# Two FFN stages rearranged: layer-norm moments taken once, expert gates applied to results, weights loaded before gates, input added by TensorE

**Trace summary.** How to read it: one execution, slowest core, us unless ns; L and a number is a source line. 1 busy time by engine, 2 the same in 40 slices (tenths; PEclk the granted TensorE clock), 3 DMA queues, 4 the chain that set the end, 5 groups by cost and what they waited for, 6 DMA issues and landing times. The chain is left out here.

```text
span 1184.8 us, 25711 instructions
## 1 busy us (share of the span) xinstructions
PE 1053.6 (89%) x7981; PEld 849.6 (72%) x7981; DVE 894.0 (75%) x1768; ACT 734.1 (62%) x1367; POOL 671.6 (57%) x667
## 2 busy tenths in 40 slices
PE   6889999999999999999999998568974898999996
PEld 5678888888888888888888886345853666666664
DVE  5877887787787788788778774666756488899997
ACT  4556666666666666666666665544443777777774
POOL 4266676676676676667667666110320676676772
PEclk9999999999999999999999999798997899999998
DMA  5333534444353353443434330100001202221101
GB/s 117 68 75 75 117 72 100 98 89 96 78 114 81 67 122 73 89 109 77 102 83 103 83 76 4 47 1 1 1 1 39 80 13 65 80 69 53 53 1 36
DMA packets 57720, 80.18 MB, mean 68 GB/s; under 512 B 26515, under 2 KB 38734, under 8 KB 56654
## 3 DMA queue, kind: packets, MB, share of 16 engines
q1 hardware_dynamic: 55478, 79.17, 28.3%
q10 hardware_dynamic: 2208, 0.59, 0.3%
HBM read 19.63 MB, written 1.11 MB: 18 GB/s over the span
## 5 line engine op out<-in xcount | busy, mean ns | idle before, releaser
L596 POOL TENSOR_TENSOR probs_lo<-probs 128x512 f16<-128x512 f32 x384 | 393.8, 1043 | 248.5 <-ACT probs L439 247.3
L460 DVE TENSOR_REDUCE maxes<-bank_m 128x1 f32<-128x512 f32 x512 | 348.9, 689 | 82.6 <-PE bank_m L268 76.1
L439 ACT ACTIVATE probs<-bank_s 128x512 f32<-128x512 f32 x512 | 305.1, 600 | 86.8 <-PE bank_s L356 61.8
L1228 POOL TENSOR_TENSOR hidden_lo<-hidden,hidden_hi 128x512 fp32r<-128x512 f32 x111 | 173.5, 1585 | 92.5 <-ACT hidden_hi L1377 92.2
L349 PE MATMUL bank_s<-qa,ka 128*128 128x512 f32 x512 | 217.8, 425 | 3.0 <-DVE v_parts L507 2.5
L268 PE MATMUL bank_m<-ka,qa 128*128 128x512 f32 x512 | 211.1, 412 | 6.2 <-DMA ka<-tk_lo 3.9
L356 PE MATMUL bank_s<-qb,kb 65*128 65x512 f32 x512 | 205.6, 402 | 1.2 <-DMA qb<-negmax 1.2
L291 PE MATMUL bank_o<-v_now,probs 128*128 128x129 f16 x2048 | 200.6, 220 | 1.4 <-DVE probs_lo L536 1.3
L291 PEld LDWEIGHTS bank_o<-v_now,probs 128*128 128x128 bf16 x2048 | 175.4, 97 | 22.3 <-issue 20.7
L268 PEld LDWEIGHTS bank_m<-ka,qa 128*128 128x128 f32 x512 | 158.6, 310 | 38.5 <-DVE maxes L460 12.6
L287 PE MATMUL bank_o<-v_now,probs_lo 128*128 128x65 f16 x2048 | 184.6, 193 | 0.0
(11 more groups left out here) (226 smaller groups left out, 1591.9 us busy)
## 6 DMA issues: line engine op xcount, KB each, us to landing
qa<-tq_hi SPq DMA_DIRECT2D x64, 256.0 KB, 4.0
v_now<-v_parts SPq DMA_DIRECT2D x32, 260.0 KB, 2.3
ka<-tk_hi SPq DMA_DIRECT2D x32, 256.0 KB, 2.9
ka<-tk_lo SPq DMA_DIRECT2D x32, 256.0 KB, 4.9
kb<-tk_hi SPq DMA_DIRECT2D x32, 256.0 KB, 5.0
qb<-tq_lo SPq DMA_DIRECT2D x32, 256.0 KB, 5.1
gates_on_all<-gate_rows SPq DMA_DIRECT2D x8, 1024.0 KB, 4.7
e_raw<-in_L_ffn_ew_dram SPq DMA_DIRECT2D x16, 256.0 KB, 5.2
```

The lines of the kernel that those rows point to most:

```text
L439: nc.scalar.activation(probs[:, c, u, :], bank_s[u % 2][:], ACT.Exp, scale=SCALE).then_inc(exp_done, 1)
L460: nc.vector.tensor_reduce(maxes[:, j // 2, j % 2:j % 2 + 1], bank_m[j % 2][:], AX.X, ALU.max).then_inc(m_reduced, 1)
L596: nc.gpsimd.tensor_tensor(probs_lo[:, c, u, :], p, hi, ALU.subtract).then_inc(lo_pool, 1)
L1228: nc.gpsimd.tensor_tensor(h_lo[:, f, :], h[:, f, :], h_hi[:, f, :].bitcast(F32), ALU.subtract).then_inc(lo_pool, 1)
```

**Timings so far.**

- median of 3 runs: 1187.3 us (1186.91 to 1188.91)
- the profiled execution: 1186.8 us, span 1184.8 us
- TensorE matmuls (PE): 1053.6 us busy, 89%
- VectorE (DVE): 894.0 us, 75%
- ScalarE (ACT): 734.1 us, 62%
- GpSimd (POOL): 671.6 us, 57%

**Reference program.**

```python
x = layernorm(x + attention16(x))                  # 16 heads, 64 wide
# quantised FFN, 512 wide, on the normalised x
h = layernorm(x) * gamma + beta
x = layernorm(x + 0.5 * (silu(h @ w1 + b1) @ w2 + b2))
x = layernorm(x + attention1(x))                   # one head, 128 wide
# mixture of experts: one shared FFN, 8 experts, top 2
n = x * rsqrt(mean(x * x) + 1e-8) * norm_w
shared = relu(n @ sw1 + sb1) @ sw2 + sb2
comb = top-2 shares of sigmoid(n @ router.T)       # tokens x 8, the rest 0
h = relu(n @ ew1[e] + eb1[e])                      # 512 wide
routed = sum over e of comb[:, e] * (h @ ew2[e] + eb2[e])
x = layernorm(x + shared + routed)
```

**Modification.**

- `quantised_ffn`: the second layer norm's scale is worked out from the moments of the first, so each chunk is measured once on entry; ScalarE or VectorE writes `h` from the raw `X`; TensorE runs the first product of a chunk ahead of the second product of the chunk before, with `y` in two buffers; the residual is kept at half scale.
- `attend_once`: its layer norm also writes `n_tok`, the normalised input of the experts, from the same moments. The shared FFN's weights, the biases and the router are loaded in `quantised_ffn` and prepared here.
- `mix_experts`: the hidden tile is no longer gated. Each FFN's second product starts its own PSUM sum; VectorE takes it with `(bank + b2) * gates` and adds it to `y_sum`. VectorE rounds half of the hidden tiles (`f` = 1, 3), ScalarE the others. The hidden tile has four buffers in place of two. An expert's weights are requested before the gates. At the end TensorE adds `X` into PSUM by a product with the identity, and the last layer norm reads PSUM.

```diff
 # quantised_ffn
+            def root(c):
+                act.wait_ge(moments, c + 1)
+                nc.scalar.activation(std[:, c, 1, :], mv[:, c, :, 1], ACT.Sqrt, bias=eps[:, 1:2], scale=1.0 + EPS)
+                nc.scalar.activation(std[:, c, 0, :], mv[:, c, :, 1], ACT.Sqrt, bias=eps[:, 0:1]).then_inc(rooted, 1)
...
             for c in range(CHUNKS):
+                first(c)
                 if c + 1 < CHUNKS:
                     turn(c + 1)
+                if c:
+                    second(c - 1)
...
 # attend_once, finish(c)
-                ln.moments_of(dve, x, c)
-                ln.apply(dve, x, x, c)
...
+                for dst, which, done in ((n_tok[:, 4 * c:4 * c + 4, :], 1, n_done), (x, 0, x_done)):
+                    for j in range(4):
+                        last = nc.vector.tensor_scalar(dst[:, j, :], x[:, j, :], mv[:, j, 0:1], rstd[:, which, j:j + 1],
+                                                       ALU.subtract, ALU.mult)
...
 # mix_experts
+        HI_DVE = (1, 3)
-            for t in range(T):
-                nc.vector.tensor_tensor_reduce(out=n_tok[:, t, :], in0=X[:, t, :], in1=X[:, t, :], scale=1.0, scalar=0.0,
-                                               op0=ALU.mult, op1=ALU.add, accum_out=sums[:, t:t + 1]).then_inc(squared, 1)
...
                 with sp.Fori(1, NE // 2) as m:
                 for d in range(2):
-                    sp.wait_ge(h_gated, TILES * (2 * m + d - 1))
-                    load_gates(2 * m + d, 1 - d)
-                    sp.wait_ge(w_lo_ready, 2 * m + d + 1)
-                    load(2 * m + d)
+                    sp.wait_ge(w_lo_ready, 2 * m + d)
+                    load(2 * m + d)
+                    sp.wait_ge(y_taken, CK * (2 * m + d))
+                    load_gates(2 * m + d, 1 - d)
...
-                nc.vector.tensor_tensor(h[:, f, :], r[:, f % 2, :], gates[half][:, c * CH:(c + 1) * CH], ALU.mult).then_inc(h_gated, 1)
+                nc.vector.tensor_copy(h_hi[:, f, :], r[:, f, :]).then_inc(hi_dve, 1)
...
+            def take(n, half, c, loads=None):
+                nc.vector.scalar_tensor_tensor(out=y_gated[:], in0=bank_y[c][:], scalar=b2_now[:, half, 0:1],
+                                               in1=gates[half][:, c * CH:(c + 1) * CH], op0=ALU.add, op1=ALU.mult).then_inc(y_taken, 1)
+            def add(n, c):
+                nc.vector.tensor_tensor(y_sum[:, c, :], y_sum[:, c, :], y_gated[:], ALU.add).then_inc(y_summed, 1)
...
+                for c in range(CK):
+                    lead(n, c, 1)
+                    if c < 2:
+                        take(n - 1, 1 - half, c + 2)
+                    else:
+                        take(n, half, c - 2, m + 1 if half else m + 2)
+                    lead(n, c, 3)
...
+            def put_input(c):
+                nc.tensor.matmul(bank_out[c][:], ident[:], X[:, 4 * c:4 * c + 4, :].rearrange("p t d -> p (t d)"),
+                                 start=True, stop=True)
+            def turn_output(c):
+                pe.wait_ge(y_summed, CK * NE + c + 1)
+                for j in range(4):
+                    last = nc.tensor.matmul(bank_out[c][:, j * P:(j + 1) * P], y_sum[:, c, j * P:(j + 1) * P], ident[:],
+                                            start=False, stop=True, skip_group_check=True)
...
             over_ffns(dve, ffn)
+            take(NE, 0, 2)
+            add(NE, 2)
+            sums(0)
+            take(NE, 0, 3)
+            add(NE, 3)
+            scales(0)
+            sums(1)
+            scales(1)
             for c in range(CK - 2, CK):
+                sums(c)
+                scales(c)
+            normalise(CK - 1)
```

More of the change, by code:

```diff
@@ L707, in _ @@
                 sp.dma_start(persist["w_rows"][:, n, :], a["L1_attn_" + w]).then_inc(next_in, 16)
-            sp.wait_ge(next_in, 64)
+            f0 = a["L1_ffn_ew1"].shape[2] // P
+            rows = persist["small_rows"]
+            ne = a["L1_ffn_eb2"].shape[0]
+            at = f0 * (ne + 1)
+            sp.dma_start(rows[0:f0, :], a["L1_ffn_sb1"].rearrange("(f p) -> f p", p=P)).then_inc(next_in, 16)
+            sp.dma_start(rows[f0:at, :], a["L1_ffn_eb1"].rearrange("e (f p) -> (e f) p", p=P)).then_inc(next_in, 16)
@@ new lines, in _ @@
+            sp.dma_start(rows[at:at + 1, :], a["L1_ffn_sb2"].rearrange("(o n) -> o n", o=1)).then_inc(next_in, 16)
+            sp.dma_start(rows[at + 1:at + 1 + ne, :], a["L1_ffn_eb2"]).then_inc(next_in, 16)
+            sp.dma_start(rows[at + 1 + ne:at + 1 + 2 * ne, :], a["L1_ffn_router_w"]).then_inc(next_in, 16)
+            sp.dma_start(rows[at + 1 + 2 * ne:at + 2 + 2 * ne, :], a["L1_ffn_norm_weight"].rearrange("(o n) -> o n", o=1)).then_inc(next_in, 16)
+            raw = persist["shared_raw"]
@@ L732, in turn, with first @@
                 last.then_inc(turned, 1)
-            turn(0)
-            pe.wait_ge(w1_ready, 1)
-            for c in range(CHUNKS):
+            def first(c):
                 pe.wait_ge(turned_taken, c + 1)
@@ L743, in _, with second @@
                                      start=True, stop=True).then_inc(f_filled, 1)
-                if c == 0:
-                    pe.wait_ge(w2_ready, 1)
+            def second(c):
                 if c >= 2:
-                    pe.wait_ge(z_added, c - 1)
+                    pe.wait_ge(z_added, 4 * (c - 1))
                 pe.wait_ge(f_taken, NF * (c + 1))
@@ L750, in _ @@
                     for f in range(NF):
-                        last = nc.tensor.matmul(bank_z[c % 2][:, j * P:(j + 1) * P], y[:, f, j * P:(j + 1) * P],
+                        last = nc.tensor.matmul(z_bank(c, j), y[:, c % 2, f, j * P:(j + 1) * P],
                                                 w2[:, f, :], start=(f == 0), stop=(f == NF - 1))
-                last.then_inc(z_filled, 1)
+                    if c == CHUNKS - 1 or j == 3:
+                        last.then_inc(z_filled, 1)
+            turn(0)
@@ L754, in _ @@
+            pe.wait_ge(w1_ready, 1)
+            for c in range(CHUNKS):
+                first(c)
                 if c + 1 < CHUNKS:
                     turn(c + 1)
+                if c == 1:
+                    pe.wait_ge(w2_ready, 1)
+                if c:
+                    second(c - 1)
+            pe.wait_ge(cols_ready, 1)
+            second(CHUNKS - 1)
         @block.scalar
         def _(act):
-            first_ln.root(act, 0)
+            act.dma_start(b1_rows[:], a["L0_ffn_fc1_bias"].rearrange("(f p) -> f p", p=P)).then_inc(row_in, 16)
@@ new lines, in _, with normalise @@
+            act.dma_start(affine_rows[0:1, :], row(a["L0_ffn_ln_gamma"])).then_inc(row_in, 16)
+            act.dma_start(affine_rows[1:2, :], row(a["L0_ffn_ln_beta"])).then_inc(row_in, 16)
+            def root(c):
+                act.wait_ge(moments, c + 1)
+                nc.scalar.activation(std[:, c, 1, :], mv[:, c, :, 1], ACT.Sqrt, bias=eps[:, 1:2], scale=1.0 + EPS)
+                nc.scalar.activation(std[:, c, 0, :], mv[:, c, :, 1], ACT.Sqrt, bias=eps[:, 0:1]).then_inc(rooted, 1)
+            def normalise(c):
+                act.wait_ge(shifted, c + 1)
+                if c >= 2:
+                    act.wait_ge(turned, c - 1)
+                for j in range(4):
+                    last = nc.scalar.activation(h[:, c % 2, j, :], X[:, 4 * c + j, :], ACT.Identity, bias=shift[:, c, j:j + 1],
+                                                scale=rstd[:, c, 1, j:j + 1])
+                last.then_inc(h_done, 1)
@@ new lines, in take_turned, with silu @@
+            def take_turned(c):
+                act.wait_ge(turned, c + 1)
+                nc.scalar.activation(h_turned[:, c % 2, :], bank_t[c % 2][:], ACT.Identity, bias=affine[:, 1:2],
+                                     scale=affine[:, 0:1]).then_inc(turned_taken, 1)
+            def silu(c):
+                if c >= 2:
+                    act.wait_ge(z_filled, c - 1)
+                for f in range(NF):
+                    n = NF * c + f
+                    act.wait_ge(f_filled, n + 1)
+                    nc.scalar.activation(y[:, c % 2, f, :], bank_f[n % 2][:], ACT.Silu, bias=b1[:, f:f + 1]).then_inc(f_taken, 1)
@@ L760, in _, with out_root @@
+            def out_root(c):
+                act.wait_ge(out_moments, c + 1)
+                nc.scalar.activation(out_std[:], out_mv[:, :, 1], ACT.Sqrt, bias=eps[:, 2:3]).then_inc(out_rooted, 1)
+            act.wait_ge(eps_set, 3)
+            nc.scalar.activation(first_root[:], eps[:, 0:1], ACT.Sqrt)
+            root(0)
             act.wait_ge(cols_turned, 1)
@@ L762, in _ @@
             nc.scalar.copy(affine[:], bank_b[:, NF:NF + 2]).then_inc(cols_ready, 1)
+            normalise(0)
             act.wait_ge(cols_ready, 1)
[L765 to L774, removed]
@@ L776, in _ @@
[L776 to L778 removed]
+            take_turned(0)
+            for c in range(1, CHUNKS):
+                root(c)
             for c in range(CHUNKS):
+                silu(c)
+                if c == 0:
```

(278 more changed lines are left out.)

339 lines of the change are left out of this document (135 added, 204 removed).

**After the run.** Change in run time: -4.4%.

The changed kernel takes 1134.45 us (1134.01 to 1137.75, 4 runs) beside 1188.11 us for the kernel before in the same comparison: a ratio of 0.9555, 95% interval 0.9534 to 0.9576. The profiled execution took 1134.84 us, with a span of 1133.0 us.

A forecast was written before the change was run, and what follows sets the result against it. Among the experts no engine was taken as full, the loop's waiting setting the pace, with TensorE's own pace expected afterwards. Gains of 25 + 7 + 3 + 12 - 2 = 45 us took 1187 to 1142 us, range 1131 to 1157.

The forecast's parts named there:

- The experts' gates: Seven experts: with gates out of the loop, an expert takes about 23.5 us, TensorE's own pace, gaining 25 us.
- a loop: relu, gate, rounding, rest: Experts: beyond about 23 us of matmuls, the 27 us is waiting on relu, VectorE's gate, ScalarE's rounding and GpSimd's rest.
- The takes and additions: Per expert on VectorE: eight roundings, four takes and four additions, an estimated 10 us, replace 16 gates of about 19 us.
- The rival: Experts: VectorE's copies and additions stretch GpSimd's rests past 2.3 us, expert above 27.5 us, about 1190 us; slower given 0.03.
- The quantised FFN: Quantised FFN, 37 us of TensorE work in 56 us: measuring once and running the first product ahead gives about 12 us.
- Entering the experts: Stretch entering the experts: work leaves it, two chunks of second normalisation are added before it; net gain about 7 us.
- The shared FFN: Shared FFN with the router: loses stalls worth about 3 us.
- the end: Kernel's end: all four chunks' last sums follow the last product; the 10.8 us tail and identity products cost about 2 us more.

**Why the prediction was right, and where its terms were off.**

The prediction was 1142 us, 1131 to 1157, and the kernel took 1134.45 us. The direction, the bound and the time held; the reason given for the experts' old pace left out the main one. Of the 51.8 us between the two spans, 29.1 come from seven experts whose 16 gates each are gone.

**The experts' gates (predicted 25 us from seven experts, measured 29.1).** The forecast that an expert would fall to TensorE's own pace held: from 27.0 to 22.9 us, where 96 matmuls at the 0.233 us between starts seen in the new trace make 22.4 us. It predicted 23.5 us because it counted the spacing as 0.24 us and left some waits over.

The prediction ascribed the waiting to a loop: relu, gate, rounding, rest. The main cause of the old pace is that VectorE instructions with two SBUF inputs and GpSimd's rests take turns. In the kernel before, a VectorE product issued during a rest ended about 0.55 us after that rest, and a rest issued during such a product about 1.16 us after it. An expert holds 12 rests and 22 such products (16 gates, four rests on VectorE, two weight splits). An estimate from these steps, 12 x 1.16 + 22 x 0.55, is 26.0 us of turns, nearly the whole expert of 27.0 us.

Three runs fit this. With the gates left in the loop, with the same waits, but reading one operand from PSUM in seven of the eight experts, the kernel took 1165.42 us: the gate fell from 1.2 to 0.69 us, GpSimd's rest from 1.6 to 1.33 us, and an expert from 27.0 to 24.0 us. This is the run that tells the two readings apart, since the loop and its waits stayed and only the length of its steps changed; it leaves six two-input products, 17.2 us of turns by the same estimate. With the gates still computed from SBUF but their result unused, the kernel took 1188.23 us, a ratio of 1.0001 to the kernel before: all 22 products, and so all turns, were still there. With the gates and the waits for them removed from that same kernel it took 1152.41 us. Whether the turns cost their time by filling the expert or by making the loop longer, no run separates.

The change itself leaves ten two-input products per expert (four additions, four rests, two weight splits) and adds eight roundings on VectorE.

So of the 4.6 us per expert that lie between the old pace and that without gates, moving one operand to PSUM alone returns 3.0; the hop may carry part of the other 1.6, which no run separates from the gate's remaining work.

The page "SBUF — State Buffer" of the Trainium skill, section "Who interferes with whom", states that a VectorE instruction with two SBUF inputs contends with a GpSimd instruction that reads SBUF, and that one with at most one SBUF input, outside the two-port modes, does not. These runs agree: 1786 ns at most against 678 at least for a gate from SBUF, and a mean of 687 ns from PSUM.

**The takes and additions (predicted 10 us of VectorE with the roundings).** VectorE is busy 20.1 us per expert, not 10 plus the old 6 us of rests and weight splitting: the additions have both inputs in SBUF and average 1.42 us, the roundings 0.81 us where the shortest take 0.41. The additions lie off the loop, and the roundings' length did not show in the time: putting all of them back on ScalarE gave 1135.92 us, no measurable difference.

**The rival (rests stretched past 2.3 us, about 1190 us).** It named the right mechanism with the wrong sign: GpSimd's rests became shorter, from 1.59 to 1.41 us, since the change leaves ten two-input VectorE instructions per expert in place of 22, and only the roundings came in addition.

**The quantised FFN (predicted 12 us, measured 12.1).** The stage fell from 60.2 to 48.1 us. Which part of its rewriting gives how much was not tried.

**Entering the experts (predicted 7 us net, measured 1.3).** From the block's start to its first product 6.6 us went, but `attend_once` before it grew by 5.3 us. The prediction charged about 2 us to it, for the two last chunks that now also write `n_tok`. Those are 2.4 us, from 7.9 to 10.3 us in these rows. Another 1.4 us comes from the last 64 attention products, which took 6.8 us before (from 887.2 us) and 8.2 us after (from 875.4 us). The first line of each pair is a piece of them with nearly as many products, 20 and 21 (granted clock in the third column from the right):

```profile
890.60:892.00 1.40, 1.40 (x20) 1.30 (x18) 0.65 (x3) 0.37 (x1) 0.00 (x0) 1.00 0.00 0
...
896.30:904.20 7.90, 0.83 (x8) 0.64 (x6) 6.39 (x30) 0.59 (x2) 0.10 (x1) 0.74 0.00 1
```

```profile
878.90:881.50 2.60, 2.60 (x21) 2.13 (x20) 0.63 (x3) 0.37 (x1) 0.00 (x0) 0.58 0.00 0
...
886.00:896.30 10.30, 0.84 (x8) 0.68 (x7) 8.44 (x36) 1.00 (x5) 0.02 (x1) 0.76 0.00 1
```

In the kernel before TensorE's granted clock is back at the upper of its two levels (1.00, 2.4 GHz) here. In the changed kernel its mean is 0.58, so it is at the lower level (0.50, 1.2 GHz) for most of the stretch. TensorE had stood idle just ahead of the 64 products in both, 6.9 us before and 7.25 us after the change; why the clock came back later was not tried. The remaining 1.4 us lie in the stage ahead of these products; where was not worked out.

**The shared FFN (predicted 3 us, measured 4.8)**, and **the end (predicted 2 us worse, measured 3.4 better)**. The sum left out the eighth expert, which also loses its gates: its 16 tiles and last products fell from 35.3 to 30.8 us, although the latter hold 8.3 us with the four identity products and the turning of two chunks. The tail after the last product did grow, from 10.9 to 12.0 us.

**Weights before gates.** In neither trace does an engine wait for the transfer of an expert's weights or gates in the experts' steady stretch, so this part can explain none of the gain there.

**What to carry to other kernels.**

When VectorE and GpSimd work side by side and the same instruction has a short and a long duration in one stretch, look at where the inputs lie before looking at the loop. A VectorE instruction with two SBUF inputs costs GpSimd time too; one input from a PSUM bank that lies idle, or a multiplication moved behind a reduction (here 16 gates per expert became four takes), gives both engines their time back. To tell a shared resource from a longer loop, look in the timeline for one engine's ends a fixed step after the other's, and keep the loop while moving one operand: here that gave 3.0 of 4.6 us per expert. The opposite run, which keeps the work and drops the dependence, took exactly the old time here, but it proves less, since the work kept its place in its own engine's order and still held up what stood behind it.

**What the runs showed of the hardware.**

- A 128x512 float32 VectorE product with two SBUF inputs took 678 ns at least and up to 1786 ns beside GpSimd; with one input in PSUM its mean was 687 ns. GpSimd's own instruction went from 1291 ns to 1751 ns. The lengthening is a turn: the VectorE product ends 0.54 to 0.63 us after the GpSimd instruction during which it was issued, the GpSimd instruction 1.13 to 1.17 us after the VectorE product during which it was issued (kernel before).
- VectorE's rounding copies, with a single SBUF input, average 0.81 us beside GpSimd and take 0.41 us at their shortest. In the seven experts the 14 during which no rest ran averaged 0.41 us, the 41 others 0.92 us. So a single input does not by itself keep an instruction clear of GpSimd. The page "SBUF — State Buffer" of the Trainium skill, section "Who interferes with whom", names copies and casts among the instructions that can use both of VectorE's ports and then contend with GpSimd; the two durations agree with that.
- TensorE kept 96 matmuls of 512 columns at a granted clock of 1.00 in 22.40 us without a gap, 0.233 us each, changing weights every time.
